# Flamingo block on eight cores: another order for the head of the resampler

## The chip, the cores and the metric

The kernel runs on the eight cores of one Trainium2 chip. Each core has five engines that run their own instruction streams and meet at semaphores: TensorE (matmuls and transposes, writes to PSUM), VectorE, ScalarE, GpSimd and SyncE, which only issues transfers. The time is the device time in microseconds of the slowest core, as the median of the timed runs. No core talks to another.

## The reference

A block of four residual layers over x (4 sequences of 1024 tokens, 256 wide) with a context of 154 rows. The change lies in the first layer alone:

```
x = x + tanh(g_xattn[0]) * _L0_xattn_ref(ctx_1024, _layernorm(x), ...)     # the resampler
x = x + tanh(g_ffn[0])   * _L0_ffn_ref(_layernorm(x), ...)                 # mixture of experts
x = x + tanh(g_xattn[1]) * _L1_xattn_ref(_layernorm(x), ctx_1024, ...)
x = x + tanh(g_ffn[1])   * _L1_ffn_ref(_layernorm(x), ...)

def _L0_xattn_ref(x, latents, ...):          # x: the context; latents: the normalised tokens
    xn = _layernorm(x, gamma_media, beta_media)
    ln = _layernorm(latents, gamma_lat, beta_lat)        # so the tokens are normalised twice
    q  = ln @ Wq + bq
    kv = concatenate([xn, ln], axis=1) @ Wkv + bkv       # 1178 keys and values
    k, v = split(kv); 8 heads of 128
    out = softmax(q k^T / sqrt(128)) v
    return out @ Wo + bo
```

A layer norm is (x - m) / sqrt(v + 1e-5); for an already normalised row of variance v / (v + 1e-5) the second one divides by sqrt(v / (v + 1e-5) + 1e-5).

## The kernel before, in words

Each core takes one half of one sequence: 512 own tokens (four tiles of 128 rows, TILES = 4) and one token next to them, the halo token, whose query needs only one column. It needs the other half's 512 rows (xo) and the 154 context rows (mA, mB) as keys and values too. Matmuls run on float32r operands, and each operand is split into a high part (rounded copy) and a low part (the rest), so a product is three matmuls.

The head of the resampler, up to the first scores:

1. SyncE and ScalarE each issue loads in program order: own rows x, xo, context, a table of columns (gamma, beta and biases), the first head's weights wkq, the first two heads' value weights wv, the whole Wq (wq, for the halo query), wkT, and others.
2. VectorE takes statistics of all ten tiles, adds epsilon, ScalarE takes a square root, VectorE refines it (newton_rsqrt: four small linked operations), and for the tokens does a second root and refinement (L531 to L536). Then it scales xo (L539), the own rows to z (L542) and the context (L545).
3. TensorE turns them (L701 to L704) into six pieces in the list XJ: 2 halves of the width x (xo, own, context), piece i in PSUM bank i. Each piece is brought to gamma and beta (ScalarE, L441, for the first half of the width; VectorE, L565, for the second), copied as the high part (ScalarE, L447, to kvh) and subtracted as the low part (VectorE, L552, to kvl).
4. The halo query: a column xq is taken out of kvh and kvl (L557), and TensorE multiplies it by each head's Wq: the **halo group**, 16 matmuls of one column that the trace shows as 32 (L804). VectorE adds bq (L572). It is needed for the **wkT group**, as many one-column matmuls (L827) behind the first scores, and through it for the halo's scores one step later.
5. **Jobs**: six matmuls each into one bank, then a high part with the bias on ScalarE (L460) and a low part on VectorE (L585). A head's keys are three jobs of 394 columns and its query one of 512. ORDER lists all jobs, ENTRY the first four (head 0: k0, k1, k2, q). A job waits until the job before it in its bank has been read (job_lo). Banks alternate between 6 and 0 for the first four. The next job, k0 of head 1, stands ahead of the first scores.
6. **Scores** of step 0 (L754, nine matmuls), the wkT group, and then 32 steps of scores, softmax, transposes and values. What every engine does in a step is written out by hand in the loop over w; nothing is scheduled by a planner.

GpSimd splits the weights (split_kq, split_v: a copy and a subtraction), copies a few duplicate columns (kv_set) and clears pads. The mixture of experts, the second attention and the last layer follow; the change leaves them alone.

## Time and profile before

| | us |
|---|---|
| timed runs, median (lowest to highest) | 571.22 (570.74 to 572.61) |
| profiled execution, span of the slowest core (core 1) | 569.1 |
| spans of the eight cores | 558.0 to 569.1 |
| TensorE matmuls busy on core 1 | 468.2 (82%) |
| VectorE, ScalarE, GpSimd busy on core 1 | 394.3, 263.8, 148.8 |
| first transpose, halo group, first score, wkT group on core 1 | 22.16, 27.26, 42.97, 44.71 |

The profile shows one execution. For this one only the span is known, from the first to the last instruction of a core; the timed runs count a little more around it. Engines are called PE (TensorE matmul), PEld (its weight loads), DVE (VectorE), ACT (ScalarE), POOL (GpSimd) and SP (SyncE) in it; a number such as L804 is a line of the kernel. A row of the timeline merges like instructions that follow each other: start, length, engine, line, operation, what it writes and reads, the count, and in brackets how long the engine sat idle before it and what ended that.
### The profile page before, as it was taken

How to read it: one execution, taken by the hardware profiler on the slowest of the kernel's cores; microseconds unless marked ns; L12 is line 12 of the kernel's file. 1: busy time of each engine (PE TensorE's matmuls, PEld its weight loads, DVE VectorE, ACT ScalarE, POOL GpSimd, SP SyncE). 2: the span in 40 equal slices, each digit the busy share in tenths (PEclk: the TensorE clock that was granted, in tenths of full speed). 3: DMA queues.
4: the chain of work that ended last, by engine and by line, in shares of the span. 5: the costliest groups of instructions: out<-in, count | busy, mean ns of one | idle time of the engine just before them, and what ended most of it. 6: DMA issues, size and time to landing. Idle time of an engine off the chain costs nothing. (4 is left out here: it accounts for less than half of the span.)

```text
span 569.1 us, 8919 instructions; the slowest of 8 cores (558.0 to 569.1 us)
## 1 busy us (share of the span) xinstructions
PE 468.2 (82%) x3325; PEld 436.2 (77%) x3325; DVE 394.3 (69%) x781; ACT 263.8 (46%) x523; POOL 148.8 (26%) x235
## 2 busy tenths in 40 slices
PE   0499799999999999999849699988879779973724
PEld 0398698999999999999738698988879657752712
DVE  2823577667676767676765779769979766756766
ACT  1422454555555555545326345243337447743642
POOL 0401111131113111011014668269825020000002
PEclk9998999999999999999977899989989968996756
DMA  7500032101000000000035065954453000000001
GB/s 180 193 1 0 1 123 74 29 2 47 0 29 2 29 2 9 1 10 2 2 93 209 3 168 145 310 134 143 138 148 87 1 0 1 2 1 1 0 1 37
DMA packets 13777, 33.51 MB, mean 59 GB/s; under 512 B 1805, under 2 KB 5863, under 8 KB 12071
## 3 DMA queue, kind: packets, MB, share of 16 engines
q1 hardware_dynamic: 12704, 30.93, 18.4%
q10 hardware_dynamic: 1031, 2.02, 1.2%
q8 instruction: 27, 0.44, 0.3%
q14 instruction: 15, 0.12, 0.1%
HBM read 32.28 MB, written 0.66 MB: 58 GB/s over the span
## 5 line engine op out<-in xcount | busy, mean ns | idle before, releaser
L405 POOL COPY x_p<-x_p 128x26 f32<-128x26 f32 x64 | 11.1, 206 | 185.0 <-ACT x_p L495 185.0
L591 DVE TENSOR_TENSOR x_ptl<-x_ps,x_pth 128x512 fp32r<-128x512 f32 (+1 forms) x96 | 50.1, 549 | 9.0 <-ACT x_pth L465 8.8
L465 ACT ACTIVATE x_pth<-x_ps 128x512 fp32r<-128x512 f32 (+1 forms) x96 | 47.0, 526 | 18.0 <-PE x_ps L742 17.5
L1228 PE MATMUL moe_ps<-moe_gh,moe_wh 128*128 128x256 f32 (+1 forms) x160 | 47.2, 295 | 6.0 <-DVE moe_gl L1172 5.9
L1212 PE MATMUL moe_ps<-moe_xh,moe_wh 128*128 128x258 f32 x160 | 48.0, 300 | 1.3 <-DVE moe_xl L1124 1.3
L742 PE MATMUL x_ps<-all_ident,x_p 128*128 128x128 f32 x320 | 45.9, 274 | 1.9 <-DVE all_wraw L661 1.1
L1212 PE MATMUL moe_ps<-moe_xl,moe_wh 128*128 128x258 f32 x160 | 47.1, 294 | 0.0
L1212 PE MATMUL moe_ps<-moe_xh,moe_wl 128*128 128x258 f32 x160 | 46.8, 293 | 0.0
L1228 PE MATMUL moe_ps<-moe_gh,moe_wl 128*128 128x256 f32 (+1 forms) x160 | 46.5, 290 | 0.0
L1228 PE MATMUL moe_ps<-moe_gl,moe_wh 128*128 128x256 f32 (+1 forms) x160 | 46.4, 290 | 0.0
L646 DVE TENSOR_SCALAR_CACHE_REDUCE x_p<-x_ps 128x1182 f32<-128x1182 f32 x32 | 44.3, 1383 | 3.0 <-PE x_ps L754 1.8
L1086 ACT ACTIVATE moe_sil<-moe_ps,all_cols 128x514 f32<-128x514 f32 x32 | 22.1, 690 | 46.7 <-PE moe_ps L1212 46.7
L775 PE MATMUL x_ps<-x_pth,x_vh 128*128 128x256 f32 (+1 forms) x144 | 42.6, 296 | 0.6 <-DVE x_yh L626 0.4
L495 ACT ACTIVATE x_p<-x_p,x_nmx 128x1178 f32<-128x1178 f32 x32 | 40.9, 1278 | 4.6 <-DVE x_p L646 3.8
L1170 DVE CAST moe_gh<-moe_gf 128x514 fp32r<-128x514 f32 x40 | 34.5, 864 | 10.2 <-PE moe_ps L1228 6.1
L775 PE MATMUL x_ps<-x_pth,x_vl 128*128 128x256 f32 (+1 forms) x144 | 40.6, 282 | 0.0
L775 PE MATMUL x_ps<-x_ptl,x_vh 128*128 128x256 f32 (+1 forms) x144 | 40.4, 281 | 0.0
L742 PEld LDWEIGHTS x_ps<-all_ident,x_p 128*128 128x128 f32 x320 | 37.0, 141 | 4.0 <-issue 1.6
L1166 DVE TENSOR_TENSOR moe_gf<-moe_sil,moe_gate 128x514 f32<-128x514 f32 x32 | 32.5, 1016 | 8.1 <-ACT moe_sil L1086 6.7
L1172 DVE TENSOR_TENSOR moe_gl<-moe_gf,moe_gh 128x514 fp32r<-128x514 f32 x40 | 37.0, 924 | 1.4
L1228 PEld LDWEIGHTS moe_ps<-moe_gh,moe_wh 128*128 128x128 f32 x160 | 31.4, 196 | 7.4 <-DVE moe_gl L1172 7.2
L754 PE MATMUL x_ps<-x_kh,x_qh 128*128 128x394 f32 x96 | 35.7, 372 | 0.5 <-DVE x_ql L585 0.5
(391 smaller groups left out, 1462.5 us busy)
## 6 DMA issues: line engine op xcount, KB each, us to landing
moe_gate<-moe_cw_rows SPq DMA_DIRECT2D x64, 128.5 KB, 4.3
all_wraw<-in_wmoe SPq DMA_DIRECT2D x5, 1024.0 KB, 6.7
moe_raw<-in_wmoe SPq DMA_DIRECT2D x5, 1024.0 KB, 7.6
x_early<-in_wf SPq DMA_DIRECT2D x1, 2048.0 KB, 10.6
x_raw_kq<-in_wkq SPq DMA_DIRECT2D x7, 256.0 KB, 3.4
x_early<-in_xc SPq DMA_DIRECT2D x1, 1562.0 KB, 10.4
x_raw_v<-in_wv SPq DMA_DIRECT2D x4, 256.0 KB, 5.9
x_p<-in_wkT SPq DMA_DIRECT2D x1, 1024.0 KB, 15.6
```

The source lines that it names most:

```text
L465: act.activation(turn_dst(pth, x, lo, hi), turn_src(x, g), ACT.Copy).then_inc(hi_done, 1)
L495: act.activation(row, row, ACT.Exp, bias=nmx[:, w % 2:w % 2 + 1], scale=-1.0, accum_out=sums[:, w % (2 * TILES):w % (2 * TILES) + 1]).then ...
L591: last = dve.tensor_tensor(turn_dst(ptl, x, lo, mid), turn_src(x, g)[:, 0:mid - lo, :], turn_dst(pth, x, lo, mid).bitcast(F32), ALU.subtract)
L646: dve.tensor_scalar(p[:, w % NP, 0:3 * SN].rearrange("p (b c) -> p b c", c=SN), scores, -R_SCALE, R_BIG, ALU.mult, ALU.min, accum_out=nmx[ ...
L742: last = pe.transpose(ps[:, TURN + (x + g) % 2, (n - lo) * P:(n - lo + 1) * P], p[:, x % NP, DUP + n * P:DUP + (n + 1) * P], ident[:, :])
L754: last = pe.matmul(scores[:, c, :], q[:, n % 2, t * P:(t + 1) * P], k[:, n % 2, c * SN:(c + 1) * SN], start=(i == 0), stop=(i == 2))
L775: pe.matmul(out, v[:, s, c, :], x[u % 2][:, c, :], start=(c == 0 and i == 0), stop=False)
L1166: dve.tensor_tensor(gf[:, u % 2, :], sil[:, u % 2, :], gate[:, q % NG, :], ALU.mult).then_inc(gate_done, 1)
L1170: dve.tensor_copy(gh[:, u % 2, :], gf[:, u % 2, :]).then_inc(high_done, 1)
L1172: dve.tensor_tensor(gl[:, u % 2, :], gf[:, u % 2, :], gh[:, u % 2, :].bitcast(F32), ALU.subtract).then_inc(g_split, 1)
L1212: last = pe.matmul(out, w[:, s, cut], x[:, k, cols], start=(i == 0), stop=(i == 3 * KT - 1))
L1228: last = pe.matmul(out_bank(d, half), w[:, s, cut], x[:, u % 2, out_cols(half)], start=False, stop=(u == BLOCKS - 1 and i == 2 and (half = ...
```

## The change

- **Loads.** SyncE loads the own rows in two transfers, then xo, waits until the own rows have landed, and only then issues wv, wq, wkT, the halo rows, the rows table and wo. ScalarE issues only context, columns and wkq.
- **Roots.** The two norms of the tokens become one: with v the variance, 1 / sqrt(v (1 + eps) + eps^2) is their product. The own tiles' root comes first and alone, xo's and the context's come in a second one.
- **Own tokens first.** VectorE scales the own rows before the context's statistics; TensorE turns them tile by tile (turn_rows) and runs the query job of head 0 (now first in ENTRY), and only then turns xo and the context.
- **Who does what.** All gamma and beta operations are on ScalarE now, as is the high part of the first head's weights; VectorE makes its low part. GpSimd splits wv only when all rows are scaled, and the second head's weights behind its column copies. The tanh of the gates goes behind the first four jobs on ScalarE.
- **Halo group.** Its matmuls stand behind the first four jobs.

The core of the diff:

```diff
-        XJ = [(k, part) for part in (1, 0, 2) for k in range(KT)]
+        XJ = [(k, part) for part in range(3) for k in range(KT)]
...
-        ENTRY = kq(0)
+        ENTRY = kq(0)[-1:] + kq(0)[:-1]
...
-            sp.dma_start(xres[:, 0:TILES, :], A["x"][0:OWN, :].rearrange("(t p) d -> p t d", p=P)).then_inc(d_x, 16)
+            two = TILES // 2
+            for i in range(2):
+                sp.dma_start(xres[:, i * two:(i + 1) * two, :], A["x"][i * OWN // 2:(i + 1) * OWN // 2, :].rearrange("(t p) d -> p t d", p=P)
+                             ).then_inc((d_x, d_x2)[i], 16)
             sp.dma_start(xo[:, :, :], A["x"][OWN:SEQ, :].rearrange("(t p) d -> p t d", p=P)).then_inc(d_xo, 16)
-            sp.dma_start(xres[:, TILES, :], A["x"][HALO:HALO + P, :]).then_inc(S.loaded, 16)
+            sp.wait_ge(d_x2, 16)
             sp.dma_start(raw_v[:, :], A["wv"][0]).then_inc(d_v, 16)
+            sp.dma_start(wq_all, A["wq"].rearrange("(k p) n -> p k n", p=P)).then_inc(d_wq, 16)
             sp.dma_start(wkT, A["wkT"]).then_inc(d_wkT, 16)
+            sp.dma_start(xres[:, TILES, :], A["x"][HALO:HALO + P, :]).then_inc(d_rows, 16)
+            sp.dma_start(S.rows[:, :], A["rows"]).then_inc(d_rows, 16)
+            sp.dma_start(raw_o[:, :], A["wo"][0]).then_inc(d_o, 16)
...
-            split_kq(0)
-            split_v(0)
-            split_kq(1)
-
-
-            pool.wait_ge(x_lo, 2 * KT)
+            pool.wait_ge(x_lo, KT)
             for t in (kvh, kvl):
                 pool.tensor_copy(t[:, :, 0:DUP], t[:, :, DUP:2 * DUP].bitcast(F32)).then_inc(kv_set, 1)
+            pool.wait_ge(z_ready, Z_ALL)
+            split_v(0)
             pool.wait_ge(x_lo, len(XJ))
             own.wait()
             for t in (kvh, kvl):
                 for r in (1, 2):
                     pool.tensor_copy(t[:, :, TAIL + r * R_SET:TAIL + r * R_SET + R_TAIL], t[:, :, TAIL:TAIL + R_TAIL].bitcast(F32)
                                      ).then_inc(kv_set, 1)
+            split_kq(1)
...
-            act.dma_start(S.rows[:, :], A["rows"]).then_inc(S.loaded, 16)
-            act.dma_start(wq_all, A["wq"].rearrange("(k p) n -> p k n", p=P)).then_inc(d_wq, 16)
-            act.dma_start(raw_o[:, :], A["wo"][0]).then_inc(d_o, 16)
             act.wait_ge(one_set, 1)
             act.activation(one[:, :], one[:, :], ACT.Sqrt)
             act.wait_ge(stats, 1)
-            act.activation(root[:, :], var[:, :], ACT.Sqrt).then_inc(rooted, 1)
-            act.wait_ge(stats, 2)
-            act.activation(root[:, 0:MEDIA], var[:, 0:MEDIA], ACT.Sqrt).then_inc(rooted, 1)
-            act.wait_ge(S.loaded, 48)
-            act.activation(S.tg[:, :], S.col("gates"), ACT.Tanh).then_inc(tanhed, 1)
-
-            def full(i):
-
-                lo, hi = XCOLS[XJ[i][1]]
+            act.activation(root[:, OWN_N], var[:, OWN_N], ACT.Sqrt).then_inc(rooted, 1)
+            act.wait_ge(d_kq, 16)
+            act.activation(wh[:, 0], raw_kq[:, :].rearrange("p (a k c) -> p a k c", a=2, k=KT), ACT.Copy).then_inc(kq_high, 1)
+            act.wait_ge(d_cols, 16)
+            for i, (k, part) in enumerate(XJ):
+                lo, hi = XCOLS[part]
                 gamma, beta = affine(i)
                 act.wait_ge(x_turned, i + 1)
-                act.activation(ps[:, i, 0:hi - lo], ps[:, i, 0:hi - lo], ACT.Identity, bias=beta, scale=gamma).then_inc(x_full[0], 1)
-
-            full(0)
-            for i, (k, part) in enumerate(XJ):
-                lo, hi = XCOLS[part]
-                act.wait_ge(x_full[k], i // KT + 1)
+                act.activation(ps[:, i, 0:hi - lo], ps[:, i, 0:hi - lo], ACT.Identity, bias=beta, scale=gamma).then_inc(x_full, 1)
+                act.wait_ge(x_full, i + 1)
                 act.activation(kvh[:, k, DUP + lo:DUP + hi], ps[:, i, 0:hi - lo], ACT.Copy).then_inc(x_hi, 1)
-                if k == 0 and i + KT < len(XJ):
-                    full(i + KT)
+                if i == 0:
+                    act.wait_ge(stats, 2)
+                    act.activation(root[:, REST_N], var[:, REST_N], ACT.Sqrt).then_inc(rooted, 1)
...
+            act.activation(S.tg[:, :], S.col("gates"), ACT.Tanh).then_inc(tanhed, 1)
...
+            def twice_normed(n):
+
+                return dve.tensor_scalar(var[:, n], mv[:, n, 1], 1.0 + EPS, EPS * EPS, ALU.mult, ALU.add)
...
+            for t in range(TILES):
+                if t % 2 == 0:
+                    dve.wait_ge((d_x, d_x2)[t // 2], 16)
+                own.step(dve.bn_stats(st[:, t, :], xres[:, t, :]))
+            own.wait()
+            for n in range(TILES):
+                own.step(dve.bn_aggr(mv[:, n, :], st[:, n, :]))
+            own.wait()
+            twice_normed(OWN_N).then_inc(stats, 1)
+            dve.wait_ge(d_xo, 16)
+            for t in range(TILES):
+                own.step(dve.bn_stats(st[:, TILES + t, :], xo[:, t, :]))
+            dve.wait_ge(stats, 1)
+            dve.wait_ge(rooted, 1)
+            newton_rsqrt(own, dve, var[:, OWN_N], root[:, OWN_N], r1[:, OWN_N])
+            for t in range(TILES):
+                dve.tensor_scalar(z[:, t, :], xres[:, t, :], mv[:, t, 0:1], r1[:, t:t + 1], ALU.subtract, ALU.mult).then_inc(z_ready, 1)
+            dve.wait_ge(d_m, 32)
+            own.step(dve.bn_stats(st[:, MEDIA, :], mA))
+            own.step(dve.bn_stats(st[0:CTX - P, MEDIA + 1, :], mB))
+            own.wait()
+            for n in range(TILES, NST):
+                r = slice(0, CTX - P) if n == MEDIA + 1 else slice(0, P)
+                own.step(dve.bn_aggr(mv[r, n, :], st[r, n, :]))
+            own.wait()
+            own.step(twice_normed(LAT_N))
+            own.wait()
+            dve.tensor_scalar(var[:, MEDIA_N], mv[:, MEDIA_N, 1], EPS, None, ALU.add).then_inc(stats, 1)
+            x_low(0)
+            dve.wait_ge(kq_high, 1)
+            dve.tensor_tensor(wl[:, 0], raw_kq[:, :].rearrange("p (a k c) -> p a k c", a=2, k=KT), wh[:, 0].bitcast(F32),
+                              ALU.subtract).then_inc(kq_split, 1)
+            dve.wait_ge(stats, 2)
+            dve.wait_ge(rooted, 2)
+            newton_rsqrt(own, dve, var[:, REST_N], root[:, REST_N], r1[:, REST_N])
+            x_low(1)
+            for t in range(TILES):
+                n = TILES + t
+                dve.tensor_scalar(xo[:, t, :], xo[:, t, :], mv[:, n, 0:1], r1[:, n:n + 1], ALU.subtract, ALU.mult).then_inc(z_ready, 1)
+            for m, r, n in ((mA, slice(0, P), MEDIA), (mB, slice(0, CTX - P), MEDIA + 1)):
+                last = dve.tensor_scalar(m, m, mv[r, n, 0:1], r1[r, n:n + 1], ALU.subtract, ALU.mult)
+            last.then_inc(z_ready, 1)
+            for i in range(KT, 2 * KT):
+                x_low(i)
+            dve.wait_ge(x_lo, 2 * KT)
+            dve.tensor_tensor(xq[:, :], kvh[:, :, DUP + HALO].bitcast(F32), kvl[:, :, DUP + HALO].bitcast(F32), ALU.add).then_inc(xq_made, 1)
+            for i in range(2 * KT, 3 * KT):
+                x_low(i)
+            dve.wait_ge(d_cols, 16)
...
+            turn_rows(0)
+            pe.wait_ge(x_lo, KT)
+            job(0)
+            turn_rows(1)
+            turn_media()
+            pe.wait_ge(kv_set, 2)
+            job(1)
+            pe.wait_ge(x_lo, 2 * KT)
+            job(2)
+            pe.wait_ge(x_lo, 3 * KT)
+            job(3)
...
-            pe.wait_ge(kv_set, 2)
-            pe.wait_ge(x_lo, len(XJ))
-            for m in range(len(ENTRY)):
-                job(m)
```

On TensorE before, from the last transposes to the first scores (xo, p: rows; kvh, kvl: turned rows' high and low part; wh, wl: weights; xq: the halo column; kh, qh: keys and query):

```order
L701 MATMUL x_ps<-all_ident,x_p 128x128 x3
L703 MATMUL x_ps<-all_ident,x_p 128x128 [waits x0_z_ready]
L704 MATMUL x_ps<-all_ident,x_p 128x26
L703 MATMUL x_ps<-all_ident,x_p 128x128 [waits x0_z_ready]
L704 MATMUL x_ps<-all_ident,x_p 128x26
L804 MATMUL x_ps<-x_xq,all_wraw 128x1 [waits x0_d_wq,x0_xq_made]
L804 MATMUL x_ps<-x_xq,all_wraw 128x1 x15
L728 MATMUL x_ps<-x_kvh,x_wh 128x394 [waits x0_kq_split,x0_x_lo,x0_kv_set]
L728 MATMUL x_ps<-x_kvl,x_wh 128x394
```

The halo group stood between the transposes and all four jobs. The same engine now, from the last of the own rows' transposes on:

```order
L707 MATMUL x_ps<-all_ident,x_p 128x128 [waits x0_z_ready]
L707 MATMUL x_ps<-all_ident,x_p 128x128
L741 MATMUL x_ps<-x_kvh,x_wh 128x512 [waits x0_kq_split,x0_x_lo]
L741 MATMUL x_ps<-x_kvl,x_wh 128x512
L741 MATMUL x_ps<-x_kvh,x_wl 128x512
L741 MATMUL x_ps<-x_kvh,x_wh 128x512
L741 MATMUL x_ps<-x_kvl,x_wh 128x512
L741 MATMUL x_ps<-x_kvh,x_wl 128x512
L707 MATMUL x_ps<-all_ident,x_xo 128x128 [waits x0_z_ready]
```

The six matmuls of the query's job now stand between the own rows' transposes and those of xo. On the same engine, around the halo group's new place:

```order
L741 MATMUL x_ps<-x_kvh,x_wl 128x394
L828 MATMUL x_ps<-x_xq,all_wraw 128x1 [waits x0_d_wq,x0_xq_made]
L828 MATMUL x_ps<-x_xq,all_wraw 128x1 x15
L741 MATMUL x_ps<-x_kvh,x_wh 128x394 [waits x0_kq_split,x0_job_lo]
L741 MATMUL x_ps<-x_kvl,x_wh 128x394
```

The halo group now stands between the fourth job and the fifth. On ScalarE before, from the roots to the first job's high part:

```order
L430 ACTIVATE x_root<-x_var 128x10 [waits x0_stats]
L432 ACTIVATE x_root<-x_var 128x8 [waits x0_stats]
L434 ACT_TABLE_LOAD
L434 ACTIVATE all_tg<-all_cols 128x4 [waits all_loaded]
L441 ACTIVATE x_ps<-x_ps,all_cols 128x512 [waits x0_x_turned]
L447 ACTIVATE x_kvh<-x_ps 128x512 [waits x0_x_full_act]
L441 ACTIVATE x_ps<-x_ps,all_cols 128x512 [waits x0_x_turned]
L447 ACTIVATE x_kvh<-x_ps 128x512 [waits x0_x_full_dve]
L447 ACTIVATE x_kvh<-x_ps 128x512 [waits x0_x_full_act]
```

And now, the same stretch:

```order
L437 ACTIVATE x_root<-x_var 128x4 [waits x0_stats]
L439 ACTIVATE x_wh<-x_raw_kq 128x512 [waits x0_d_kq]
L445 ACTIVATE x_ps<-x_ps,all_cols 128x512 [waits x0_x_turned,x0_d_cols]
L447 ACTIVATE x_kvh<-x_ps 128x512 [waits x0_x_full]
L450 ACTIVATE x_root<-x_var 128x6 [waits x0_stats]
L445 ACTIVATE x_ps<-x_ps,all_cols 128x512 [waits x0_x_turned]
L447 ACTIVATE x_kvh<-x_ps 128x512 [waits x0_x_full]
L445 ACTIVATE x_ps<-x_ps,all_cols 128x512 [waits x0_x_turned]
L447 ACTIVATE x_kvh<-x_ps 128x512 [waits x0_x_full]
```

The second root stands between the first and the second own piece, the weights' copy ahead of them, and the high part of job 0 comes behind all six pieces.

## Rows read from the trace of the kernel before

**Rows 1.** Cores: span from first to last instruction, mean granted TensorE clock
```profile
core 1: 569.1 us, clock 0.927
...
core 3: 558.5 us, clock 0.925
```

**Rows 2.** Core 1, one line's instructions: duration ns min/median/max, first and last start
```profile
L754 PE MATMUL x_ps<-x_kh,x_qh x96: 339/347/447, 43.0 to 270.4; 128*128 128x394 f32 x96
```

**Rows 3.** Core 3, the same line
```profile
L754 PE MATMUL x_ps<-x_kh,x_qh x96: 340/347/444, 37.8 to 264.5; 128*128 128x394 f32 x96
```

**Rows 4.** Timeline, core 1, head on VectorE and GpSimd: start, us, engine, line, instruction
```profile
12.54 1.41 DVE L517 BATCH_NORM_STATS2 x_st<-x_xo 128x6 f32<-128x256 f32 x4 [2.40 <-DMA x_xo<-in_x]
...
14.62 0.76 DVE L524 BATCH_NORM_AGGREGATE x_mv<-x_st 128x2 f32<-128x6 f32 x10
15.12 0.61 POOL L344 CAST x_wh<-x_raw_kq 128x512 fp32r<-128x512 f32 x1 [12.67 <-DMA x_raw_kq<-in_wkq]
...
17.71 1.27 POOL L356 TENSOR_TENSOR x_wvl<-x_raw_v,x_wvh 128x512 fp32r<-128x512 f32 x1
17.89 1.11 DVE L531 TENSOR_TENSOR x_r<-x_mv,x_r 128x8 f32<-128x8 f32 x1
...
19.69 0.20 DVE L59 RECIPROCAL x_r<-x_root 128x8 f32<-128x8 f32 x1 [0.28 <-ACT x_root L432]
...
20.73 1.38 DVE L539 TENSOR_SCALAR x_xo<-x_xo,x_mv,x_r 128x256 f32<-128x256 f32 x4
```

**Rows 5.** Timeline, core 1, turning and splitting the rows, start of the halo group
```profile
22.16 1.97 PE L701 MATMUL x_ps<-all_ident,x_xo 128*128 128x128 f32 x8 [22.16 <-DVE x_xo L539]
23.31 0.75 ACT L441 ACTIVATE x_ps<-x_ps,all_cols 128x512 f32<-128x512 f32 x1 [2.14 <-PE x_ps L701]
...
24.09 0.60 ACT L447 ACTIVATE x_kvh<-x_ps 128x512 fp32r<-128x512 f32 x1
...
25.11 0.67 DVE L552 TENSOR_TENSOR x_kvl<-x_ps,x_kvh 128x512 fp32r<-128x512 f32 x1
...
26.65 0.46 ACT L441 ACTIVATE x_ps<-x_ps,all_cols 128x154 f32<-128x154 f32 x1
...
27.26 6.99 PE L804 MATMUL x_ps<-x_xq,all_wraw 128*128 128x1 f32 x32 [0.34 <-DVE x_xq L557]
...
29.68 0.30 ACT L447 ACTIVATE x_kvh<-x_ps 128x154 fp32r<-128x154 f32 x1 [0.92 <-DVE x_ps L565]
```

**Rows 6.** Timeline, core 1, jobs, scores and the wkT group
```profile
34.58 0.53 PE L728 MATMUL x_ps<-x_kvl,x_wh 128*128 128x394 f32 x1
...
34.91 0.53 PE L728 MATMUL x_ps<-x_kvh,x_wl 128*128 128x394 f32 x1
...
42.17 0.75 DVE L585 SCALAR_TENSOR_TENSOR x_ql<-x_ps,all_cols,x_qh 128x512 fp32r<-128x512 f32 x1 [1.41 <-ACT x_qh L460]
...
42.97 0.45 PE L754 MATMUL x_ps<-x_kh,x_qh 128*128 128x394 f32 x1 [0.47 <-DVE x_ql L585]
...
44.71 3.63 PE L827 MATMUL x_ps<-x_hq,x_p 128*128 128x1 f32 x32
```

**Rows 7.** Core 1, stretches: busy us of PE, PEld, DVE, ACT, POOL, clock, DMA
```profile
34.00:38.20 4.20, 4.20 (x15) 4.20 (x15) 0.80 (x2) 0.59 (x1) 0.17 (x1) 1.00 0.00 0
...
48.20:51.90 3.70, 3.63 (x15) 3.34 (x15) 0.80 (x2) 1.78 (x3) 0.35 (x1) 0.54 0.00 0
```

**Rows 8.** Core 1, the stretch of the first loads
```profile
2.00:10.70 8.70, 0.00 (x0) 0.00 (x0) 1.48 (x5) 1.49 (x2) 0.45 (x5) 1.00 0.76 184
```

**Rows 9.** Timeline, core 3, its halo group
```profile
24.64 4.33 PE L804 MATMUL x_ps<-x_xq,all_wraw 128*128 128x1 f32 x32 [0.34 <-DVE x_xq L557]
```

**Rows 10.** Core 0, stretches from the start of its halo group
```profile
25.60:31.40 5.80, 5.80 (x32) 5.80 (x32) 2.85 (x6) 1.09 (x3) 1.05 (x6) 0.60 0.00 0
31.40:36.90 5.50, 5.50 (x18) 5.50 (x19) 1.27 (x3) 1.18 (x2) 0.17 (x1) 0.50 0.00 0
36.90:40.40 3.50, 3.26 (x16) 2.36 (x14) 1.53 (x3) 1.49 (x3) 0.00 (x0) 0.99 0.02 5
```

More of the change, by code:

```diff
@@ L185, in resample_stage @@
         st, mv = sb("st", [P, NST, 6]), sb("mv", [P, NST, 2])
[L186 removed]
+        var, root, r1 = sb("var", [P, NST]), sb("root", [P, NST]), sb("r1", [P, NST])
         nmx, sums, rt = sb("nmx", [P, 2]), sb("sums", [P, 2 * TILES]), sb("rt", [P, 4])
@@ L248, in resample_stage, with kq_jobs @@
         ORDER = ENTRY + [j for s in MAKES for j in s]
+        def kq_jobs(n):
+            return max(ORDER.index(j) for j in kq(n)) + 1
         EARLY = len(ENTRY) + sum(len(s) for s in MAKES[0:TILES])
@@ L601, in _ @@
                 job(m)
+            dve.wait_ge(hq_done, 1)
+            dve.tensor_tensor(hq[:, :], ps[:, YB, 0:R_HEADS], S.col("bq"), ALU.add).then_inc(hq_made, 1)
             def y_part(u):
```

94 lines of the change are left out of this document (25 added, 69 removed).

## The prediction

> **What bounds the kernel now.** I read the list of cores first: the slowest core gives the time, here core 1 with a span of 569.1 us, 10.6 us behind core 3 [rows 1]. The profiled execution is told by its span alone; the median of the three timed runs, 571.22 us, lies 2.1 us above it. I work on the span and add those 2.1 us. Then the timeline of the head, since the change touches nothing else: TensorE does nothing until 22.16 us [rows 5]. So the question is how much of a shift of the head reaches the end. The first and last start of the score matmuls answer it: 43.0 and 270.4 us on core 1 (227.4 apart), 37.8 and 264.5 on core 3 (226.7 apart) [rows 2, 3]. A head that differs by 5.2 us leaves the body the same within 0.7 us: a shift goes through. The point to watch is the end of the second group of one-column matmuls (the wkT group, L827), since all that follows stands behind it on TensorE: on core 1 it starts at 44.71 and takes 3.63, to 48.34 [rows 6].
>
> **The chain to the third job after the change.** It is walked on core 1 from the arrival of the other half's rows (xo), 12.54 us [rows 4]; the own rows arrive earlier and their four statistics are done by then. VectorE still has the four xo statistics in front of the own root: 1.41, to 13.95. The single refinement is four small links; five such lie between 19.69 and 20.73 [rows 4], 0.21 each, so 0.83: 14.8. Four normalisations at the 1.38 of L539 [rows 4]: 16.2. Next are two media statistics (0.35 each as in L517's 1.41 for four), six of ten aggregations (0.76 for ten [rows 4]: 0.47) and three small ones with waits (0.45): 17.85. The removed second refinement and root were 17.89 to 20.73, 2.84 us [rows 4], and 1.1 of that was one small operation lying beside GpSimd's subtraction (17.71 for 1.27 [rows 4]), which moves away too. This is what the change saves on VectorE.
> ScalarE turns the first own piece in two operations, 0.75 and 0.60 [rows 5], from 16.65 (two transposes behind the last normalisation) to 18.05. VectorE: low part 0.67 [rows 5], low part of the first weights, moved here, the same form, 0.67, refinement 0.83, second low part 0.67: 20.95. Before the change the xo rows were already being scaled at 20.73; now they follow at 20.95, with the media rows done at 22.95.
> TensorE: job 0 (q, six matmuls of 512 columns). Cold ones of 394 columns start 0.33 apart [rows 6], so 512 take 0.43: 2.56, to 23.55. It has had hardly any work before, so cold is a safe assumption. The eight xo transposes, 1.97 [rows 5], end at 25.5, and the media ones at 26.8; job 1 fits behind them. ScalarE now does all six pieces alone: two of 0.75 + 0.60, two of 0.46 + 0.30 [rows 5], small gaps: 25.5 to 29.9. Only then is it free for job 0's result: 0.75 on ScalarE as for a piece of that width, and 0.75 on VectorE [rows 6], to 31.4. Job 2 needs job 0's bank, so it starts at 31.4. TensorE idles some 3 us before that. In the kernel before, the halo group used this stretch: it began at 27.26 [rows 5], and the first job at 34.1.
> The transfers: x, xo, ctx, cols and wkq are 1.59 MB; the core had moved 184 GB/s over 8.7 us, 1.60 MB, by 10.7 us [rows 8], and xo was there at 12.54, where VectorE's wait for it ended [rows 4]. If holding the later loads back gives their share to these, xo lands at 10.7, 1.8 earlier; if not, nothing is gained. I take the middle, 0.9, since nothing in the trace separates the two: job 2 at 30.5.
> By the Trainium skill, DMA: Bandwidth & Descriptors, section "Queues, rings and completion order", each DMA engine takes the descriptors of one queue in ring order, so loads issued behind xo on its own queue could not have delayed it and holding them back would buy nothing. By that rule the 0.9 falls away and the sum below is 0.9 later. This trace does not show the order within a queue.
>
> **From job 2 to the end of the wkT group.** Jobs 2 and 3: twelve matmuls, 2.2 us warm (nine score matmuls fill 42.97 to 44.71, 0.19 each [rows 6]) or 3.95 cold: I take 3.1. The halo group, now alone on the path: 4.33 on core 3 [rows 9], 6.99 on core 1 [rows 5]; I take 5.6, near the 5.8 of core 0's stretch [rows 10]. Then job 4. After a group of one-column matmuls the clock is low: on core 0 the granted share is 0.60 through the group and 0.50 until 36.9, 5.5 us into dense work, and 0.99 only behind that [rows 10]; on core 1 it falls to 0.54 behind the wkT group [rows 7]. So job 4 costs 2.0 and not 1.1. Scores then start at 30.5 + 3.1 + 5.6 + 2.0 + 0.1 = 41.3, against 42.97 before: 1.7 earlier. But the nine score matmuls, warm before (1.74), now follow the halo group closely and are cold: 2.95. The wkT group was warm before (3.63). Five microseconds of dense work stand ahead of it now; the rise took 4.2 us on core 1 (dense from 34.1, and only 15 weight loads in the 4.2 us to 38.2 [rows 7]) and 5.5 on core 0. So I take it to start warm in three cases of four, and costs 3.6, or 7.0 in the fourth: 4.4. It ends at 41.3 + 2.95 + 4.4 = 48.65, against 48.34: 0.3 later. Behind it the clock is low in both. Span 569.1 + 0.3, and with the 2.1 around it 571.5 us: no change that can be told. (A measurement of this kernel tells about 0.3%, 1.7 us, from no change.)
> The Trainium skill, TensorE: Matmul & The Clock Gate, section "Part 4: PE-mode transpose", says the full clock does not engage for transposes. In that case job 2 and 3 would be cold (3.95, not 3.1) and the sum 0.85 later. The trace is against it: core 3 ran its halo group at 4.33 / 32 = 0.135 us each [rows 9] and core 1 at 6.99 / 32 = 0.22 [rows 5], though nothing but transposes stands ahead of it on either, so on core 3 they had raised the clock.
>
> **What costs nothing.** The high part of the first head's weights moves from GpSimd to ScalarE, which now waits for their load ahead of the first piece. It ended at 15.12 [rows 4]; 0.6 for the copy gives 15.7, and the piece is ready at 16.65: cover 0.9 us, and a later load is late one for one. The tanh with its table load moves behind job 3 on ScalarE, under the halo group (4.3 us or more against 1.5). The value weights' split waits for 22.95 and is needed at job 6; the second head's split starts behind the last tails at about 31 and takes 2, needed by job 4 at 39: cover 6 us; without it each microsecond late is one on the path. On SP's queue six loads stand ahead of the second head's weights, 2.9 MB from about 9 us; at the rate of [rows 8] they last until some 25 us, and the wait costs nothing before 31. The wq load (1 MB) is needed at 33. The one-root formula changes two tiny operations.
>
> **Rivals.** (1) Faster. Loads arrive 1.8 early, the clock is up during jobs 2 and 3 and most of the halo group: 29.6 + 2.2 + 4.3 + 2.0 + 0.1 = 38.2; scores 2.95, wkT 3.6: 44.75, which is 3.6 earlier: 567.6 us. With jobs and scores warm as well the bound is 29.6 + 2.2 + 4.3 + 1.1 + 1.75 + 3.6 = 42.55, 5.8 earlier. For it: the structure itself is shorter, two jobs and 2.84 us of roots leave the path. Against it: ScalarE's six pieces and job 0's bank hold job 2 back until 31.4, and the two one-column groups now stand within 5 us of each other.
> (2) Slower. The clock does not rise between the halo group and the wkT group, which then costs 7.0 instead of 3.6: 41.3 + 2.95 + 7.0 = 51.25, 2.9 later: 574.1 us. It decides on a core where the wkT group begins before the clock has risen: the two rises seen came 4.2 and 5.5 us after dense work began, and 5.0 us of it stand there. With cold jobs, a halo group of 7.0 and no earlier load the bound is 31.4 + 3.95 + 7.0 + 2.0 + 2.95 + 7.0 = 54.3, 6.0 later. For it: all cores draw again for the clock and the slowest one counts; against it: dense work does not end at the scores if the group is short.
> (3) The shift is real but is eaten: an earlier head moves each later stretch against the clock's changes, and the largest of eight cores stays. Price 0: 571.2. Cores 1 and 3 differ by 6 us in the head and 10.6 in span, so 4 to 5 us come from elsewhere and can hide 1 or 2. It is within my forecast.
>
> **How the numbers follow.** No change (my forecast, with the third rival): 0.40; its own range is 569.6 to 573.2. Faster: 0.31. Slower: 0.29. The ends of the range are the first rival's bound less what seldom comes together (567.0, 4.2 earlier) and the second's (575.0, 3.8 later); about 1 in 10 is left out on either side.
>
> **What would show it.** Right: in the profile after, the own rows are turned from about 15 us; the first job stands at about 21 and the third at 29.5 to 31.5, with an idle gap of TensorE of 2 to 4 us before it; scores start at 39 to 43; the score matmuls stand 0.33 apart; stages behind are unchanged in length. Wrong: xo lands before 10.5 or after 13; the third job starts before 29; the score matmuls stand 0.19 apart and the wkT group takes 3.6 us on most cores (then faster); or it takes 6 to 7 on the slowest (then slower).

## The result, and where the time went

The changed kernel took 574.68 us (median of 20 runs) beside 572.56 us of the kernel before on the same chips. The ratio is 1.0047, 95% interval 1.0027 to 1.0066. By the ratio it is slower by 2.7 us, just under half a per cent. The two medians lie only 2.1 us apart because two of the 20 runs of the kernel before, at 593.39 and 604.81 us, fell into a slower state of the chip, which the ratio leaves out. The forecast was 571.5, no change.

From the list of cores of the profiled execution after:

```profile
core 1: 570.1 us, clock 0.915
...
core 5: 573.1 us, clock 0.909
core 6: 561.1 us, clock 0.926
```

Core 5 ends last, at 573.1 us. Core 1 of the kernel before had ended at 569.1 with a mean clock of 0.927 [rows 1]. The timeline of TensorE on core 5 (start, duration, instructions; L707 turns rows, L741 is a job's matmul, L828 the halo query's group, L767 the scores, L847 the wkT group):

```profile
13.40 1.97 PE L707 MATMUL x_ps<-all_ident,x_p 128*128 128x128 f32 x8 [13.40 <-DVE x_p L542]
19.45 0.79 PE L741 MATMUL x_ps<-x_kvh,x_wh 128*128 128x512 f32 x1 [4.07 <-DVE x_kvl L523]
...
26.14 0.34 PE L741 MATMUL x_ps<-x_kvh,x_wl 128*128 128x394 f32 x1
29.85 0.66 PE L741 MATMUL x_ps<-x_kvh,x_wh 128*128 128x394 f32 x1 [3.36 <-issue]
30.31 0.53 PE L741 MATMUL x_ps<-x_kvl,x_wh 128*128 128x394 f32 x1
30.64 0.53 PE L741 MATMUL x_ps<-x_kvh,x_wl 128*128 128x394 f32 x1
...
33.92 6.82 PE L828 MATMUL x_ps<-x_xq,all_wraw 128*128 128x1 f32 x32
40.60 0.68 PE L741 MATMUL x_ps<-x_kvh,x_wh 128*128 128x394 f32 x1
...
42.72 0.53 PE L767 MATMUL x_ps<-x_kh,x_qh 128*128 128x394 f32 x1
43.04 0.53 PE L767 MATMUL x_ps<-x_kl,x_qh 128*128 128x394 f32 x1
...
45.67 3.72 PE L847 MATMUL x_ps<-x_hq,x_p 128*128 128x1 f32 x32
...
55.42 0.34 PE L767 MATMUL x_ps<-x_kh,x_qh 128*128 128x394 f32 x1
```

The last row is the first score matmul of the second step; the prediction did not follow the path so far. It stands behind the wkT group and the jobs of the first step. I call its start, as a mean over the eight cores, M; it is the mark by which every kernel below is compared. The stretches of the same core (busy us of PE, PEld, DVE, ACT, POOL, then the granted clock, DMA share, GB/s):

```profile
25.00:28.60 3.60, 1.49 (x7) 1.10 (x7) 2.09 (x5) 3.51 (x9) 0.28 (x2) 1.00 0.14 53
28.60:34.00 5.40, 4.15 (x14) 4.18 (x14) 1.91 (x3) 0.95 (x2) 2.28 (x5) 0.50 0.14 50
34.00:40.60 6.60, 6.60 (x33) 6.60 (x32) 0.63 (x1) 2.08 (x3) 0.00 (x0) 0.50 0.01 2
40.60:45.70 5.10, 5.10 (x17) 5.10 (x18) 0.80 (x2) 0.59 (x1) 0.17 (x1) 0.50 0.00 0
45.70:49.30 3.60, 3.60 (x34) 3.60 (x32) 1.40 (x2) 0.00 (x0) 0.00 (x0) 0.97 0.00 0
```

In the idle stretch before job 2 the granted share falls from 1.00 (2.4 GHz) to 0.50 (1.2 GHz), and on this core it stays there for 17 us: jobs 2 and 3, the halo group, job 4 and the scores all run at the low level. Cores 2 and 7 did much the same. On the other five the clock was up again for most of the halo group, which took 3.7 to 4.0 us there, but job 4 behind it ran at the low level on all eight. On core 1 the wkT group did too:

```profile
32.95 3.99 PE L828 MATMUL x_ps<-x_xq,all_wraw 128*128 128x1 f32 x32
...
37.28 0.53 PE L741 MATMUL x_ps<-x_kvl,x_wh 128*128 128x394 f32 x1
...
41.87 6.82 PE L847 MATMUL x_ps<-x_hq,x_p 128*128 128x1 f32 x32
```

In the kernel before, jobs 0 and 1 of core 1 still stood 0.33 apart [rows 6]. The 1.00 in the first line of [rows 7] does not speak against that, since the clock column shows no change before the first one recorded. From job 2 on the matmuls of 394 columns stood 0.18 to 0.19 apart, the high level, and so did the scores, which after the change stood 0.33 apart. Job 2 of core 1 before:

```profile
38.41 0.34 PE L728 MATMUL x_ps<-x_kvl,x_wh 128*128 128x394 f32 x1
38.59 0.34 PE L728 MATMUL x_ps<-x_kvh,x_wl 128*128 128x394 f32 x1
```

From the second step's scores to the next stage nothing changed in length. M to the first matmul with weights of the next stage (L1212 before, L1232 after) is 245.5 to 245.6 us on every core of both kernels. What comes behind differs from execution to execution: the mean span less M is between 510.3 and 513.7 us in the 14 executions profiled here, so a single span can't tell 2 us. The scores' first and last start on core 5, the row that answers to [rows 2, 3], are 229.0 us apart (227.4 and 226.7 before), and the 1.6 us more lie in the first step:

```profile
L767 PE MATMUL x_ps<-x_kh,x_qh x96: 337/347/532, 42.7 to 271.7; 128*128 128x394 f32 x96
```

The table has, for every kernel run, the ratio to the kernel before (with its interval) and the means over the eight cores of one profiled execution, in us, read from the starts in the eight timelines. "Halo" is from the group's start to the next job's start, with a dash where that holds more than the group. M counts from the start of the profile, and the ratio is of the timed runs.

```
kernel                         ratio (interval)         job 2  halo from  halo  scores  scores to M     M
before                         1                         35.4    25.8     5.7    40.2      11.1       51.3
after                          1.0047 (1.0027-1.0066)    29.9    33.7     4.9    40.6      13.3       53.9
e1  group early                0.9993 (0.9970-1.0016)    33.4    28.1     5.3    39.0      11.1       50.0
e2  before, loads only         0.9997 (0.9974-1.0021)    34.4    24.9     5.6    39.2      11.2       50.4
e3  before, group late         1.0062 (1.0036-1.0088)    33.1    36.2     3.6    41.6      13.2       54.8
e8  groups in halves           0.9997 (0.9973-1.0020)    31.1    28.1     -      40.4       9.9       50.3
e11 after, gap filled          1.0004 (0.9979-1.0029)    29.9    32.1     3.9    37.6      12.9       50.5
e4  after, pieces shared       1.0057 (1.0023-1.0091)    28.6    32.1     5.4    39.6      12.7       52.3
e12 group early, shared        0.9970 (0.9947-0.9993)    32.1    26.9     5.2    37.8      11.1       48.8
e9  halves, shared             0.9950 (0.9923-0.9976)    29.2    26.9     -      38.0      10.0       48.0
e5  after, group cut           0.9929 (0.9902-0.9955)    29.9    33.7     0.6    35.5      11.0       46.6
e6  before, group cut          0.9948 (0.9926-0.9970)    32.9    25.8     -      37.7      11.1       48.8
e10 after, old load order      1.0067 (1.0040-1.0095)    29.9    33.7     4.5    40.3      13.2       53.4
e13 gap filled, shared         0.9986 (0.9958-1.0015)    28.7    31.0     4.2    37.2      13.3       50.5
```

Two things are seen in its first two rows. The scores start 0.4 later, not earlier, although job 2 starts 5.5 earlier. And from the scores to M it takes 2.1 more. Together M is 2.6 later, and the time 2.7. Of the 2.1 the scores take 0.8, the wkT group 0.9 and the jobs behind it the rest.

An M is a mean of eight cores but of one execution. Kernels whose difference should not touch the path differ by 0.5 (after and e10), so a difference below 1 us is not read.

### The profile page after: what moved, and what is told of

Read it like the earlier page. It is cut to its first block and busy times, and to the rows that moved or that the text cites. A ratio compares the mean times of both kernels' runs of the same rounds, so it can differ in the third digit from the quotient of the medians.

```text
span 573.1 us, 8926 instructions; the slowest of 8 cores (561.1 to 573.1 us)
## 1 busy us (share of the span) xinstructions
PE 469.9 (82%) x3325; PEld 437.6 (76%) x3325; DVE 391.0 (68%) x777; ACT 265.9 (46%) x527; POOL 147.5 (26%) x233
## 5 line engine op out<-in xcount | busy, mean ns | idle before, releaser
L415 POOL COPY x_p<-x_p 128x26 f32<-128x26 f32 x64 | 11.1, 206 | 185.2 <-ACT x_p L497 185.2
L1248 PE MATMUL moe_ps<-moe_gh,moe_wh 128*128 128x256 f32 (+1 forms) x160 | 46.6, 291 | 7.1 <-DVE moe_gl L1192 7.0
L1232 PE MATMUL moe_ps<-moe_xh,moe_wh 128*128 128x258 f32 x160 | 47.6, 298 | 1.7 <-DVE moe_xl L1144 1.3
L1232 PE MATMUL moe_ps<-moe_xl,moe_wh 128*128 128x258 f32 x160 | 46.9, 293 | 0.0
L1232 PE MATMUL moe_ps<-moe_xh,moe_wl 128*128 128x258 f32 x160 | 46.7, 292 | 0.0
L788 PE MATMUL x_ps<-x_pth,x_vl 128*128 128x256 f32 (+1 forms) x144 | 40.6, 282 | 0.0
L1073 POOL TENSOR_TENSOR moe_wl<-moe_raw,moe_wh 128x512 fp32r<-128x512 f32 x20 | 31.8, 1594 | 18.9 <-ACT moe_wh L1085 18.9
```

Of the source, the lines that this page charges most:

```text
L788: pe.matmul(out, v[:, s, c, :], x[u % 2][:, c, :], start=(c == 0 and i == 0), stop=False)
L1073: pool.tensor_tensor(wl[:, u % NW, :], raw_of(u), wh[:, u % NW, :].bitcast(F32), ALU.subtract).then_inc(w_split, 1)
L1232: last = pe.matmul(out, w[:, s, cut], x[:, k, cols], start=(i == 0), stop=(i == 3 * KT - 1))
L1248: last = pe.matmul(out_bank(d, half), w[:, s, cut], x[:, u % 2, out_cols(half)], start=False, stop=(u == BLOCKS - 1 and i == 2 and (half = ...
```

## The experiments

The theory (T1) was that the place of the halo group made the loss: it stands in series, and near the wkT group, where it keeps TensorE at the low level. The rival (T2) was that ScalarE's chain sets the head.

**e1, the group early.** The four jobs as after, the group moved between job 1 and job 2:

```diff
             pe.wait_ge(kv_set, 2)
             job(1)
+            (halo group: waits for xq and wq, 32 matmuls)
             pe.wait_ge(x_lo, 2 * KT)
             job(2)
             pe.wait_ge(x_lo, 3 * KT)
             job(3)
-            (halo group)
```

> The changed kernel with one thing undone: the halo query's 32 one-column matmuls stand behind job 1, in the gap in which TensorE waits for job 0's bank, and jobs 2 and 3 follow them. The mark M is the start of the second step's scores (the first work behind the wkT group), a mean over the eight cores: 51.4 us before, 54.0 after. Theory T1 (place and clock: the group stands in series behind the jobs, and the two one-column groups keep TensorE at its low level): the group fills the 3.4 us of idle, M falls to 51.5, the time to 571.5 to 572.5 us. Theory T2 (ScalarE's chain of six pieces and job 0's bank set the head, the place of the group is secondary): M stays within 1 us of 54.0 and the time at about 574.5.

Measured: 0.9993, M 50.0. T1 holds and T2 falls as the cause of the loss: one moved block takes it back, 3.9 us of M, 1.5 more than T1 had said. The timeline of its core 2:

```profile
27.49 4.75 PE L824 MATMUL x_ps<-x_xq,all_wraw 128*128 128x1 f32 x32 [1.55 <-DVE x_xq L571]
...
37.73 0.45 PE L767 MATMUL x_ps<-x_kh,x_qh 128*128 128x394 f32 x1
38.02 0.34 PE L767 MATMUL x_ps<-x_kl,x_qh 128*128 128x394 f32 x1
...
39.46 3.63 PE L847 MATMUL x_ps<-x_hq,x_p 128*128 128x1 f32 x32
```

TensorE waits 1.55 us for the group's input and no longer for job 0's bank. The low level still follows the group, but jobs 2 and 3 take it, and by the scores the clock is up again (its matmuls take 0.34 us and not 0.53).

**e2, the load order alone**, on the kernel before:

```diff
-            sp.dma_start(xres[:, 0:TILES, :], ...).then_inc(d_x, 16)
+            (x in two halves, d_x and d_x2)
             sp.dma_start(xo[:, :, :], ...).then_inc(d_xo, 16)
+            sp.wait_ge(d_x2, 16)
+            (wv, wq, wkT, halo rows, rows, wo, all on this queue)
```

> The kernel before with only the new load order (x in two halves, the value weights, wq, wkT, rows and wo behind them on one queue, held back until the second half of x is there). Load theory: the held-back loads give their share of the transfer to x and xo, all that follows moves 1.5 to 2 us forward: M is 49.5 to 50 (51.4 before) and the time about 1.5 us below before. Rival (the queue serves its loads in order, so holding back buys nothing): M 51.4 within 0.5, same time.

Measured: 0.9997, M 50.4: between the two expectations. The means show why. The statistics of xo begin at 11.3 (10.8 before), so xo lands no earlier. But the first head's weights, which are on ScalarE's queue, are there at 11.6 instead of 14.1 (start of their first conversion). With that GpSimd's two subtractions lie beside VectorE's statistics and their aggregation, and no longer beside most of its small operations. On core 1 of e2 the conversion and the operation that took 1.11 us in the kernel before [rows 4] are:

```profile
11.56 0.61 POOL L352 CAST x_wh<-x_raw_kq 128x512 fp32r<-128x512 f32 x1 [9.11 <-DMA x_raw_kq<-in_wkq]
...
16.58 0.17 DVE L537 TENSOR_TENSOR x_r<-x_mv,x_r 128x8 f32<-128x8 f32 x1
```

From xo's statistics to its scaling it takes 6.8 us on the mean core instead of 8.3. M is lower by 0.9, less than M can tell, and the timing tells no difference either. That fits the Trainium skill, DMA: Bandwidth & Descriptors, section "Queues, rings and completion order": in a ring the order is kept, and the engine takes turns between the queues that have work. By that rule loads held back on one queue leave more for the other queue, and nothing for what was ahead of them on their own.

**e3, the group late, alone.** The kernel before with only its halo group (and its one VectorE addition, for which the fifth job now waits) moved behind the four first jobs:

```diff
-            (halo group)
             for m in range(len(ENTRY)):
                 job(m)
+            (halo group)
```

> The kernel before with only the halo query's group moved behind the four first jobs. T1: the group loses its cover (in before it stands beside VectorE's and ScalarE's work on the pieces), so M is 53.5 to 54.5 against 51.4 before, and the time 2 to 3 us above before. T2 (place does not matter, ScalarE's chain does): M 51.4 within 0.7, same time.

Measured: 1.0062, M 54.8. This one edit makes a loss as large as that of the change (1.0062 beside 1.0047), without any other part of it. T1 holds. Its core 4, in stretches (granted clock third from the right) and timeline rows:

```profile
38.20:41.70 3.50, 3.50 (x33) 3.48 (x32) 0.75 (x1) 0.69 (x1) 0.00 (x0) 1.00 0.02 5
41.70:45.90 4.20, 4.20 (x17) 4.20 (x17) 0.79 (x2) 0.59 (x1) 0.17 (x1) 0.59 0.00 0
46.00:50.00 4.00, 4.00 (x34) 4.00 (x32) 1.40 (x2) 0.00 (x0) 0.00 (x0) 0.86 0.00 0
50.00:57.00 7.00, 6.94 (x29) 6.64 (x29) 1.65 (x4) 2.90 (x7) 2.55 (x5) 0.59 0.00 0
```

```profile
38.21 3.63 PE L810 MATMUL x_ps<-x_xq,all_wraw 128*128 128x1 f32 x32
...
43.52 0.53 PE L756 MATMUL x_ps<-x_kh,x_qh 128*128 128x394 f32 x1
```

Here the jobs ran up to the group without a gap and the group itself was at 1.00: 3.63 us for 32. The price came behind it, in job 4 and the scores. So here the group of one-column matmuls costs twice: its own length, and the low level of the dense work that follows it.

**e11, the idle gap filled.** The changed kernel with twelve useless matmuls between job 1 and job 2:

```diff
             job(1)
+            for _ in range(12):
+                pe.matmul(ps[:, YB, 0:OWN], wh[:, 0, 1, 0, :], kvh[:, 0, DUP:DUP + OWN], start=True, stop=True)
             pe.wait_ge(x_lo, 2 * KT)
             job(2)
```

> The changed kernel with twelve added matmuls of 512 columns between job 1 and job 2, into a bank that is overwritten later: they do nothing but fill the 3.4 us in which TensorE stands idle before job 2. If the low level of jobs 2 and 3 comes from that idle gap, their matmuls now stand about 0.18 apart instead of 0.33, the halo group starts about 1.8 us earlier (32 on the mean core, 33.7 after the change), M (start of the second step's scores, mean over the cores; 54.0 after) is 51.5 to 52.5, and the time about 1 to 1.5 us below the changed kernel's. If the low level comes whatever TensorE did (or if the group alone is the cost), jobs 2 and 3 stay at 0.33 and M at 54.

Measured: 1.0004, M 50.5, so more than expected: 3.4 us of M for work that computes nothing. Its core 0:

```profile
25.70 2.97 PE L821 MATMUL x_ps<-x_kvh,x_wh 128*128 128x512 f32 x12
29.70 0.42 PE L741 MATMUL x_ps<-x_kvh,x_wh 128*128 128x394 f32 x1 [1.02 <-issue]
29.95 0.34 PE L741 MATMUL x_ps<-x_kvl,x_wh 128*128 128x394 f32 x1
30.13 0.34 PE L741 MATMUL x_ps<-x_kvh,x_wl 128*128 128x394 f32 x1
...
31.93 3.63 PE L830 MATMUL x_ps<-x_xq,all_wraw 128*128 128x1 f32 x32
```

```profile
29.60:33.00 3.40, 3.30 (x23) 3.33 (x23) 1.40 (x3) 1.44 (x3) 1.22 (x1) 1.00 0.30 78
33.00:36.00 3.00, 3.00 (x26) 3.00 (x27) 0.55 (x2) 1.23 (x2) 0.17 (x1) 1.00 0.02 7
36.00:40.00 4.00, 4.00 (x31) 4.00 (x29) 2.02 (x3) 0.59 (x1) 0.00 (x0) 1.00 0.00 0
```

Job 2 starts when it did (29.9), but at 2.4 GHz, on all eight cores. On this core, and on cores 2 and 5, jobs, group, job 4 and scores all run at the high level. On the other five the clock falls in or behind the group, later than after the change. On the mean core the scores start 3.0 earlier than after. The fall of the clock in the gap is therefore a cause of the loss, and not a mere companion of it.

**e8, both groups in halves.** The changed kernel with half the halo group before job 2 and half before job 3, and half the wkT group before the middle jobs of the first step and half behind them (with the reads of its result moved behind):

```diff
+            (halo group, heads 0 to 3)
             job(2)
+            (halo group, heads 4 to 7)
             job(3)
-            (halo group)
...
                 if w == 0:
-                    (wkT group, both halves)
+                    (wkT group, first half)
                 for m in middle:
                     job(m)
+                if w == 0: (wkT group, second half)
```

> The changed kernel with both one-column groups cut in halves and dense work between them: half of the halo group before job 2, half before job 3, half of the wkT group ahead of the middle jobs of step 0 and half behind them. T1: the first half fills the idle gap, and less low-level time follows: M (here the start of the second step's scores, behind both halves) is 50 to 51, the time 570.5 to 572. T2: M 53 to 54, the time about 574.

Measured: 0.9997, M 50.3, as expected by T1. Against e1 the halves bring nothing that the time tells: from the scores to M they take 9.9 instead of 11.1, but the scores start 1.4 later.

**e4, the pieces shared.** The changed kernel with gamma and beta of three of six pieces on VectorE, as before:

```diff
+                if k == 0:
                     act.activation(ps[:, i, 0:hi - lo], ..., bias=beta, scale=gamma)
+                else:
+                    act.wait_ge(x_full1, part + 1)     (VectorE does these)
```

> The changed kernel with gamma and beta of the second halves' pieces applied on VectorE again, as before the change, so that ScalarE has three operations less in the head. Theory T2 (ScalarE's six pieces and job 0's bank hold job 2 back): job 2 starts 1 to 1.5 us earlier (29.9 on core 5 of the changed kernel) and M falls by as much, 54.0 to 52.5 or 53. T1 alone (place of the group and clock): job 2's start moves by less than 0.5 and M stays at 54.

Measured: 1.0057, M 52.3. ScalarE's chain did hold job 2 back, 1.3 us (29.9 to 28.6), and M falls by about that (1.6), yet the time stays that of the changed kernel; its interval is 3.9 us wide and could hide 1.6. T2 names a real term, but not the cause of the loss. On four cores the halo group was still wholly at the low level, as on core 3:

```profile
32.44 6.82 PE L841 MATMUL x_ps<-x_xq,all_wraw 128*128 128x1 f32 x32
```

**e12, early and shared**: e1 and e4 together.

> The changed kernel with both: the halo group ahead of jobs 2 and 3, and the pieces shared between ScalarE and VectorE as before the change. With the halo group early alone M was 50.0. If both are additive M is 49, and the time 570 to 571 (about 1.5 us below before). If the halo group fills the gap in any case, so that ScalarE's chain no longer ends last, M stays at 50 and the time at 570.5 to 571.5.

Measured: 0.9970 (0.9947 to 0.9993), M 48.8. The two add, and this version is faster than the kernel before.

**e9, halves and shared**: e8 and e4 together.

> Both one-column groups in halves with dense work between them, and the pieces shared between the engines. The halves alone gave M 50.25 and, behind M, spans shorter by 1.5 us than the other kernels' (511.6 against 513.1). If that is real, and the sharing gives its 1 us, M is 49.3 and the time 569.5 to 571, faster than both kernels; if the part behind M was only spread of one execution, 571 to 572.

Measured: 0.9950 (0.9923 to 0.9976), 568.91 us beside 571.18, M 48.0. It has the lowest ratio of the kernels that compute everything. The part of the expectation on spans behind M was not borne out: its mean span less M is 512.3, e12's 511.2. Whether the halves are worth anything over e12 stays open, since the intervals overlap. Its core 1:

```profile
26.18 1.95 PE L837 MATMUL x_ps<-x_xq,all_wraw 128*128 128x1 f32 x16 [1.10 <-DVE x_xq L584]
29.18 3.41 PE L842 MATMUL x_ps<-x_xq,all_wraw 128*128 128x1 f32 x16
36.28 0.34 PE L780 MATMUL x_ps<-x_kh,x_qh 128*128 128x394 f32 x1
```

Sixteen one-column instructions took 1.95 us, nearly all at the high level, and 3.41 at the low one.

**e5 and e6, the group cut.** The changed kernel and the one before, each with the halo query of one head only; the other seven heads take its value. In the trace these are 4 of the 32 instructions (each of the two written matmuls is two instructions there).

```diff
-            for n in range(R_HEADS):
+            for n in range(1):
```

> The changed kernel with the halo group cut from 32 matmuls to 2 (only the first head's halo query is computed; the others take its value). M is the start of the second step's scores, a mean over the cores, 53.9 after the change. If the group stands in full on the path (T1): its 4.9 us go, and with dense work in its place the scores and the wkT group are at the high level (0.8 + 0.6): M 47.5 to 48.5, the time 5 to 6 us below the changed kernel's. If the group is only a part of a wait for something else: M 50 or later.

> The kernel before with the same cut to 2 matmuls. Its first job waits for the last low part too, which VectorE ends at 29.1 on core 4 while the job starts at 30.3; on a mean core I expect 28.7 against 31.5. So of the group's 5.6 us some 2.8 are on the path, the rest beside the pieces: M 48.5 to 49 (51.3 before), time 2.5 to 3 us lower. With the cut of the changed kernel this says how much of the group is on the path in each: 5.5 to 6.5 there, 2.3 to 3 here. If both cuts are worth the same, the place of the group is not what made the difference.

Measured: M 46.6 and 48.8, ratios 0.9929 and 0.9948. The group is worth 7.3 us of M in the changed kernel and 2.5 in the one before. That gives the account of the change in M: without the group, the rest of the change gains 2.2 (48.8 to 46.6); the group costs 4.8 more in its new place (7.3 less 2.5); the sum is +2.6, which is 51.3 to 53.9. The gain of 2.2 rests on M alone, since the intervals of the two ratios overlap. On core 5 of e5 the clock is up when the scores begin, although the same idle gap stands before job 2 (I read it so, without a run for it: jobs 2 and 3 at the low level are dense work, and nothing interrupts it):

```profile
33.85 0.85 PE L828 MATMUL x_ps<-x_xq,all_wraw 128*128 128x1 f32 x4
35.99 0.34 PE L767 MATMUL x_ps<-x_kh,x_qh 128*128 128x394 f32 x1
```

Of the 7.3, 4.3 are the group itself (job 4 starts at 34.3 and not 38.6), 0.8 job 4 at the low level, and 2.2 lie between the scores and M.

**e10, the changed kernel with the loads issued as before:**

```diff
-            sp.wait_ge(d_x2, 16)
-            (wv, wq, wkT, halo rows, rows, wo on SP)
+            (halo rows, wv, wkT on SP; rows, wq, wo on ScalarE's queue)
```

> The changed kernel with the later loads issued in the order of before (rows, wq and wo on ScalarE's queue at the start, the others behind xo without waiting). The new order on the kernel before made no difference in time (0.9997, 0.9974 to 1.0021). Loads theory: xo lands 1 us later on the mean core (its statistics began at 11.1 after the change), M 55. Rival: xo at 11.1 within 0.4 and M at 53.9 within 0.7, so that nothing of the change hangs on the order.

Measured: 1.0067, M 53.4, xo's statistics at 11.1, as in the changed kernel. The rival holds. The first head's weights again came later (converted at 13.9 on the mean core, 11.8 in the changed kernel), as in e2, but here they are not on the path: job 0 starts at 19.7 in both, so nothing of the change hangs on the order.

**e13, gap filled and pieces shared:**

> The changed kernel with the twelve filling matmuls and the pieces shared between ScalarE and VectorE. Filling alone gave M 50.5, sharing alone moved job 2 from 29.9 to 28.6. If both add: job 2 at 28.7, jobs 2 and 3 at the high level, M 49.2, time 569.5 to 570.5. If the filling then runs past the moment at which job 2 is ready (it ended at 28.9 on the mean core), job 2 stays at 29.2 and M is 49.8.

Measured: 0.9986, M 50.5. Neither expectation: job 2 did start at 28.7, and at the high level, but M did not move from e11's 50.5. On its core 0 the fall of the clock came during the group instead of later:

```profile
28.90:34.20 5.30, 5.26 (x39) 5.06 (x38) 1.96 (x4) 2.67 (x4) 1.72 (x2) 1.00 0.20 53
34.20:41.00 6.80, 6.80 (x26) 6.80 (x26) 1.04 (x3) 0.59 (x1) 0.17 (x1) 0.51 0.00 0
```

In e11 it stayed at 1.00 up to the scores' end on that core. On the mean core the 1.1 us gained in front were paid back behind it: from the group's start to the scores it takes 6.3 instead of 5.5, and from the scores to M 13.3 instead of 12.9.

## The prediction, point by point

**The head up to job 2: right.** Forecast on core 1: own rows turned from about 15, job 0 at 21, job 2 at 31.4 without an earlier load, an idle gap of 2 to 4. Measured from the arrival of xo, which came at 10.82 on core 5 and not at 12.54 as on core 1 of before [rows 4], so 1.72 earlier: job 0 at 19.45 (21 less 1.7 is 19.3), job 2 at 29.85 (31.4 less 1.7 is 29.7), gap 3.36. The own rows were turned at 13.40. So the chain held from xo's arrival on. That job 2 also fell into the range said in absolute time, 29.5 to 31.5, with a load gain of 0.9 in it that did not come, owes something to luck, as core 5 drew an earlier xo than core 1 of the kernel before.

**The loads: the 0.9 was wrong.** Holding later loads back did not bring xo: its statistics begin at 10.8 before, 11.1 after, 11.3 in e2, 11.1 in e10 on the mean core. The gain is small beside a time of 571, but it is 0.9 of the 2.2 us by which the comparison below was off. The rule of ring order that the prediction quoted from the Trainium skill (DMA: Bandwidth & Descriptors, section "Queues, rings and completion order") agrees with these runs.

**From job 2 to the end of the wkT group: each term held within about 0.7.** Jobs 2 and 3: 3.1 forecast, 3.8 on the mean core. Halo group 5.6, measured 4.9. Job 4 and the gap 2.1, measured 2.1. Scores 2.95, measured 2.6. The wkT group 4.4, measured 4.5. It was at the low level for its whole length on one core of eight. The two largest misses, jobs and halo group, cancelled, which is luck.

**The step that failed is the comparison at the end: "It ends at 41.3 + 2.95 + 4.4 = 48.65, against 48.34: 0.3 later".** Two terms made it so. First, the left side took a halo group of 5.6, from cores 0, 1 and 3, while the right side was core 1 of one execution with its own group of 6.99 [rows 5] in it. To the next job it took 6.9 on core 1 and 5.7 on the mean of the eight cores, so that core 1 had lost 1.2 there which the left side did not carry. Core 1 was dear in xo as well, 12.54 [rows 4] beside a mean of 10.8, but that stood on both sides. Second, the left side had the load gain of 0.9 in it, which the runs did not show at all (xo's statistics 0.3 later and not 0.9 earlier).

Taken mean against mean, with the prediction's own terms and no load gain, it reads: job 2 stands 18.9 behind xo (31.4 less 12.54), so with xo at 11.1 at 29.9, and 3.1 + 5.6 + 2.0 + 0.1 makes scores at 40.7 (measured 40.6). With 2.95 and 4.4 the wkT group ends at 48.1 (measured 47.7). Before, it ended at 42.0 + 3.6 = 45.6 on the mean core. That is 2.5 later (measured 2.1), near 574: the case that the prediction gave 0.29.

The rows for it were in part at hand: core 3's group took 4.33 [rows 9] and core 0's 5.8 [rows 10], beside core 1's 6.99. Core 3 could have served as a second start. Its xo statistics began 2.7 before core 1's:

```profile
9.85 1.41 DVE L517 BATCH_NORM_STATS2 x_st<-x_xo 128x6 f32<-128x256 f32 x4 [0.94 <-DMA x_xo<-in_x]
```

The forecast of 41.3 laid on that start gives scores at 38.6, 0.8 later than its 37.8 [rows 3] and not 1.7 earlier as against core 1.

**"Behind it the clock is low in both": wrong by half a microsecond.** From the wkT group's end to M it takes 5.7 before and 6.2 after.

**The rivals.** The second (slower, 574.1) came nearest in time and named the right thing, the clock between the two groups. Its mechanism was too narrow: it put the whole price on the wkT group at 7.0, which core 1 alone of eight showed. On the mean core the wkT group cost 0.9 more than before, and the rest of the price came in jobs 2 and 3, job 4, the scores and the work behind. The first (the structure gains) was there as well: without the group the change is worth 2.2 us. The third (a shift that the rest of the kernel eats) fails: M moved by 2.6 and the time by 2.7.

**The transposes.** The prediction took jobs 2 and 3 as partly at the high level. They ran at the low one on core 5 (30.31, 30.64: 0.33 apart), but because of the gap: the matmuls of job 1, right behind the transposes, took 0.34 us, the high level, and with the gap filled those of jobs 2 and 3 did too. The reading that transposes do raise the clock was right, though core 3's group [rows 9] shows it only in part, since its first instructions still ran at the low level. Core 0 of the kernel before shows it directly: with nothing but transposes ahead on TensorE, the second one of the context took 0.33 us there (first row), and 0.48 on core 1 (second row).

```profile
23.76 0.33 PE L703 MATMUL x_ps<-all_ident,x_p 128*128 128x128 f32 x1
```

```profile
26.21 0.48 PE L703 MATMUL x_ps<-all_ident,x_p 128*128 128x128 f32 x1
```

The Trainium skill (TensorE: Matmul & The Clock Gate, section "Part 4: PE-mode transpose") says that the full clock does not engage for transposes. These rows are against it for the f32 transposes of this kernel.

## What to carry to other kernels

A group of tiny matmuls should stand where TensorE would wait anyway; behind dense work and ahead of dense work it cost its length and the low clock after it, here 7.3 us instead of 2.5. The idle gap (3.4 us on core 5) in front of dense work cost more than the gap, and filler in it gave 3.4 us of M back.

When the time is that of the slowest of eight cores, compare the mean core with the mean core, or take every term on both sides from the same core. The slowest core of one execution is the one on which the chances fell badly, and an edit looks good against it where its own terms are means.
